# A scan ahead of statistics, a bias addition behind an output, a transposition behind its block's last up product, and an end finished bank by bank

## The chip, the cores and the metric

The kernel runs on all 8 cores of one Trainium2 chip. Each core works on its own part of the input, with the same program and no traffic between cores. On a core, five engines each follow an instruction list in order: TensorE (PE in the profile, with PEld for its weight loads), VectorE (DVE), ScalarE (ACT), GpSimd (POOL) and SyncE (SP, which issues the DMAs). They meet through semaphores alone: an instruction may wait until a counter has a value, and everything behind it on its engine then waits too. The metric is the device time of the slowest core in microseconds (us). Three runs of the kernel before gave 212.06, 213.3 and 238.25 us; their median is 213.3 us.

## The reference, cut to what matters

```python
x = x + _L0_attn_ref(_layernorm(x), ...)
#   sig = sigmoid(x @ W_ret + b_ret); ret = scan over tokens of 0.5 * sig + 0.5 * carry
#   h   = layernorm(x + ret) * s1 + bias1
#   out = layernorm(h + gelu_tanh(h @ W1 + b1) @ W2 + b2) * s2 + bias2
x = x + _L0_ffn_ref(_layernorm(x), ...)
#   g   = gelu(x @ ternary(W_fc))
#   out = layernorm(g) * ln_w + ln_b, then @ ternary(W_proj)
```

The input is 16 x 1024 x 256, so that a core has two sequences of 1024 tokens of width 256. The inner width of both layers is 1024. The scan runs over the tokens of a sequence.

## The kernel before, in words

A core works through four blocks (0 to 3; block 3 is LAST) of 512 tokens, two per sequence. A block goes through a first layer (the gates, the scan, W1 and W2; its result is x1) and a second layer (the normalised x1 is x2; then W_fc and W_proj in ternary form; its result is y, which is stored). Each layer has eight chunks of 128 of the 1024 inner columns. Per chunk, PE makes an up product into one of four PSUM banks (`ring`), ACT applies GELU in place and writes a high f16 part, DVE writes the low f16 part from bank and high part, and PE makes the down product, which adds up over the chunks in two banks (`acc`, for block 2's second layer `front`). PE runs the up product of a chunk three chunks ahead of the down product.

The order of the whole program is written by hand: `step(k)` on each engine is the first layer of block k, with pieces of the neighbouring blocks placed at chunk numbers (the constants at the top of the file, `..._AT`). In `step(1)`, the first layer of block 1 runs with block 2's gates and scan and block 0's x1 and x2; the second half of `step(1)` is block 0's second layer. `step(2)` and `step(3)` follow, and `second_layers` are blocks 1, 2 and LAST in the second layer.

The names that the change touches:

- Block 0's x1 is made by DVE (`first_normalised`, L1005 and L1012): two rounds of four instructions, the second of which reads `x_bias` of block 0. POOL makes `x_bias` of block 1 (`first_bias`, L430) once block 0's root is out, then two selection patterns (`pick_rows`, L470), and then waits for the statistics of block 0's x1 to make its x2 (`x2_out`, the root L362 and L367). Behind this POOL multiplies and adds a residual of block 1 (`residual`, L449 and L451) and normalises block 2's `xhat`.
- DVE also makes the ternary weights in halves: `ternary` (L853) reads the raw weights and ACT's comparison (`below`), both in SBUF. The fourth half and block 0's `x2T_lo` (L905) come last in block 1's first layer; PE's first up product of block 0's second layer waits for `x2T_lo`.
- `part_products` and `part_rows_out` on PE (L1277, L1284, L1285) make two rows from the ternary W_proj that block 0's output needs; DVE copies between them (`copy_parts`, L858) and behind them (`ternary_rows`).
- In a second layer, the layernorm over 1024 inner columns needs sums of g and of its square. DVE adds each chunk of g (`add_gates`, L971). ACT squares each chunk into one of five buffers (`squares`, L640), and POOL adds the buffers (`add_square`, L439). A square may be written only when the one that used its buffer five squares ago has been added: this is the wait on `sq_added` (`square_home` gives the buffer). `totals` (L1254) then sums over partitions on PE; for block 1 and LAST the last square isn't added but multiplied on its own. From the totals come the mean, the variance (`gate_means`, `variance_g`), POOL's root (`gate_roots`), `centre` (L947), and the output (`finish_out`, L960), which SP stores.
- LAST's x2 is normalised by POOL during block 2's second layer; PE transposes it into the two `acc` banks once block 1's outputs have left them, ACT makes its high part (`high_parts`, L584) and DVE its low part (`low_parts`, L905). PE's first up product of LAST waits for the low part.

Of the kernel before, what the change touches and what calls it, by code (L numbers as in the profile page):

```python
# [59 lines left out]
X2T_SECOND_AT, X2T_LOW_AT = {1: 3, 2: 6}, {1: 3, 2: 5}  # L60
VARIANCE_AT, CENTRE_AT, OUT_AT = 1, 2, {2: (3, 3), 3: (3,)}
OUT_FIRST_AT = (1, 2)
PARTS_AT = 6


def preln_retention_ffn_ternary_kernel(nc, x, W_ret, W1, W2, W_fcT, W_projT, columns, b_rows, out):
# [12 lines left out]
    with ExitStack() as ctx:  # L79
# [160 lines left out]
        down2, centred, y_ready = sem("down2"), sem("centred"), sem("y_ready")  # L240
        x0_first = sem("x0_first")
# [33 lines left out]
        def squares_added(b):  # L275

            return FC - 2 if b in (1, LAST) else FC - 1

# [57 lines left out]
        def _(pool):  # L336
# [161 lines left out]
            def first_layers():  # L498
# [5 lines left out]
                inverse_root("z", 0)  # L504
                first_bias(1)
                pick_rows()
# [68 lines left out]
        def _(act):  # L575
# [158 lines left out]
        def _(dve):  # L734
# [167 lines left out]
            def low_parts(b, dst_hi, dst_lo, hi_done, lo_done, banks=transposed_to()):  # L902
                for m in range(KC):
                    dve.wait_ge(hi_done, nth(b, KC, m + 1))
                    dve.tensor_tensor(dst_lo[:, m], banks[m], dst_hi[:, m], ALU.subtract).then_inc(lo_done, 1)  # L905
# [57 lines left out]
            def add_gates(b, c):  # L963
# [7 lines left out]
                dve.tensor_tensor(total, ring[c % NG][:], total, ALU.add).then_inc(g_added, 1)  # L971

# [43 lines left out]
            def second_layers():  # L1016

                for b in TAIL:
                    for c in range(FC):
                        if (b, c) == (LAST, FC - 1):  # L1020
                            add_gates(b, c)
                        low_gates(b, c)
                        if c > 0 and (b, c) != (LAST, FC - 1):
# [15 lines left out]
                        if c == X2T_LOW_AT.get(b):  # L1039
                            low_parts(b + 1, *x2T[(b + 1) % 2], x2_hi, x2_lo, transposed_to(b + 1 == LAST))  # L1040
# [7 lines left out]
            def step(k):  # L1048
# [4 lines left out]
                for c in range(FC):  # L1053
# [6 lines left out]
                    if c == GATES_AT and gates_in(k):  # L1060
# [23 lines left out]
                if k == 1:  # L1084
                    for c in range(FC):
# [5 lines left out]
                        if c == XHAT_AT:  # L1091
                            low_parts(k + 1, xhT_hi, xhT_lo, xh_hi, xh_lo)
                        if c == PARTS_AT:
# [37 lines left out]
        def _(pe):  # L1131
# [109 lines left out]
            def totals(b, n):  # L1241
# [4 lines left out]
                else:  # L1246
                    pe.wait_ge(sq_added, sq_count(b, squares_added(b)))
                    if squares_added(b) < FC - 1:
# [9 lines left out]
            def down_second(b, c):  # L1258
# [10 lines left out]
                if c == FC - 1:  # L1269
# [92 lines left out]
            def second_layers():  # L1362

                chunks = [(b, c) for b in TAIL for c in range(FC)]
                for n in range(EARLY, len(chunks) + LAG2):
# [7 lines left out]
                    if n >= LAG2:  # L1373
# [11 lines left out]
                    if n < len(chunks):  # L1385
                        b, c = chunks[n]
                        if c == 0:
                            pe.wait_ge(x2_lo, nth(b, KC, KC))
                            up_second(b, c)
                        if c == X2T_SECOND_AT.get(b):  # L1390
                            pe.wait_ge(x2_ready, nth(b + 1, 1, 1))
                            transposes(x2, x2_transposed, transposed_to(b + 1 == LAST), 1 if b + 1 == LAST else None)
# [70 lines left out]
```

## Time and profile before

| what | value |
| --- | --- |
| profiled execution, slowest core's time | 212.93 us |
| its span (core 3, first to last instruction) | 210.8 us |
| spans of the eight cores | 208.4 to 210.8 us |
| mean granted TensorE clock of the cores | 0.974 to 0.982 |
| busy: PE, DVE, POOL, ACT | 90%, 77%, 78%, 69% |
| chain that ended last: PE, DVE, ACT, DMA, POOL | 56%, 25%, 8%, 3%, 3% |

Busy shares are averages over stages with different limits, so that none of them says what the time hangs on. The chain that ended last is followed back from the last instruction, at each step to what released it. The timeline lists instructions of an engine by start and duration, with the idle time before them and what ended it in square brackets; rows that follow each other with the same form are merged. L numbers are lines of the kernel before.

### The profile page before, as it was taken

What the parts mean: (1) busy time and instruction counts of PE and PEld (TensorE: products, weight loads), DVE (VectorE), ACT (ScalarE), POOL (GpSimd) and SP (SyncE); (2) the same over time, 40 slices, a digit from 0 to 9 for tenths busy, and PEclk for the clock granted to TensorE, in tenths of its full rate; (3) what the DMA queues carried; (4) which work ended last, traced back from release to release, by engine and by line L of the source; (5) the groups of instructions that cost most, each with busy time, mean ns of one, the idle gap of its engine ahead of it and who ended that gap; (6) DMA issues with size and microseconds to landing.
All of it is one profiled execution on the core that took longest, in us unless ns stands there. A gap on an engine that the chain in (4) does not pass through costs nothing.

```text
span 210.8 us, 3579 instructions; the slowest of 8 cores (208.4 to 210.8 us)
## 1 busy us (share of the span) xinstructions
PE 189.0 (90%) x1288; PEld 130.0 (62%) x1288; DVE 162.9 (77%) x377; ACT 145.7 (69%) x228; POOL 165.5 (78%) x196
## 2 busy tenths in 40 slices
PE   1169999999999799999999999999999999799980
PEld 0146844667765467756765778566866685577760
DVE  1379869999599999799289574956298769978954
ACT  2158869967499745999376472855699998689800
POOL 3316929979984599877999989899979997998960
PEclk9999979999999999999999999999999999999975
DMA  6899600200003000000000000030000000200112
GB/s 135 243 307 288 202 0 0 82 22 2 0 0 100 2 0 0 5 0 0 0 3 0 0 3 0 0 103 0 0 2 5 0 2 3 99 0 3 50 50 100
DMA packets 7553, 9.54 MB, mean 45 GB/s; under 512 B 496, under 2 KB 6896, under 8 KB 7536
## 3 DMA queue, kind: packets, MB, share of 16 engines
q1 hardware_dynamic: 7392, 9.31, 14.7%
q8 instruction: 10, 0.16, 0.4%
q10 hardware_dynamic: 144, 0.02, 0.1%
q14 instruction: 7, 0.06, 0.1%
HBM read 7.22 MB, written 2.10 MB: 44 GB/s over the span
## 4 chain that ended last, share of the span: by engine, by line
PE 56%; DVE 25%; ACT 8%; DMA 3%; POOL 3%; issue 2%; SPq 0%; DVEq 0%; POOLq 0%; ACTq 0%
PE acc L1160 21%; PE ring L1160 20%; PE front L1160 4%; DMA wret_raw<-L_attn_W_ret_dram 3%; PE front L1254 3%; PE front L1142 3%; DVE g1T_lo L1056 2%; ACT g2T_hi L683 2%; DVE ret L911 2%; DVE w_lo L844 2%; ACT ring L623 2%; DVE acc L947 2%; DVE qproj L853 1%; DVE x L1005 1%; ACT square L640 1%
## 5 line engine op out<-in xcount | busy, mean ns | idle before, releaser
L651 ACT ACTIVATE ring<-ring,b_full,w_scale 128x512 f32<-128x512 f32 x32 | 24.0, 749 | 24.2 <-PE ring L1160 24.2
L439 POOL TENSOR_TENSOR work<-work,square 128x512 f32<-128x512 f32 x26 | 32.9, 1268 | 4.7 <-ACT square L640 2.6
L1160 PE MATMUL acc<-w_hi,g1T_hi 128*128 128x256 f16 x128 | 34.9, 273 | 0.4 <-DVE thr L829 0.4
L1160 PE MATMUL acc<-w_lo,g1T_hi 128*128 128x256 f16 x128 | 34.9, 273 | 0.0
L1160 PE MATMUL acc<-w_hi,g1T_lo 128*128 128x256 f16 x128 | 34.9, 273 | 0.0
L1056 DVE SCALAR_TENSOR_TENSOR g1T_lo<-ring,part_inv,g1T_hi 128x512 f16<-128x512 f32 x32 | 23.3, 736 | 9.4 <-ACT g1T_hi L655 9.4
L978 DVE SCALAR_TENSOR_TENSOR g2T_lo<-ring,gate_col,g2T_hi 128x512 f16<-128x512 f32 x32 | 23.8, 743 | 5.4 <-ACT square L640 3.1
L1160 PE MATMUL ring<-xhT_hi,w_hi 128*128 128x512 f16 x64 | 24.3, 379 | 0.0
L1160 PE MATMUL ring<-xhT_hi,w_lo 128*128 128x512 f16 x64 | 24.3, 379 | 0.0
L623 ACT ACTIVATE ring<-ring 128x512 f32<-128x512 f32 x32 | 19.1, 597 | 6.3 <-PE ring L1160 6.3
L1160 PE MATMUL acc<-qproj,g2T_hi 128*128 128x256 f16 x96 | 22.5, 276 | 0.3 <-DVE g2T_lo L978 0.3
L683 ACT ACTIVATE g2T_hi<-ring,gate_col 128x512 f16<-128x512 f32 x32 | 22.0, 687 | 1.1
L655 ACT ACTIVATE g1T_hi<-ring,part_inv 128x512 f16<-128x512 f32 x32 | 22.0, 687 | 1.0
L1160 PE MATMUL acc<-qproj,g2T_lo 128*128 128x256 f16 x96 | 22.5, 277 | 0.0
L1160 PE MATMUL ring<-xhT_lo,w_hi 128*128 128x512 f16 x64 | 19.2, 379 | 0.0
L971 DVE TENSOR_TENSOR work<-ring,work 128x512 f32<-128x512 f32 x28 | 19.0, 679 | 0.1
L640 ACT ACTIVATE square<-ring 128x512 f32<-128x512 f32 x28 | 16.5, 590 | 0.0
L1160 PE MATMUL ring<-w_raw,qfc 128*128 128x512 f16 x64 | 15.9, 379 | 0.4 <-DVE w_raw L905 0.4
L1160 PEld LDWEIGHTS acc<-w_hi,g1T_hi 128*128 128x128 f16 x128 | 12.5, 98 | 4.5 <-issue 0.9
L1160 PEld LDWEIGHTS acc<-w_lo,g1T_hi 128*128 128x128 f16 x128 | 12.5, 98 | 3.7
L1160 PEld LDWEIGHTS acc<-w_hi,g1T_lo 128*128 128x128 f16 x128 | 12.5, 98 | 1.4
L1160 PE MATMUL ring<-x2T_hi,qfc 128*128 128x512 f16 x32 | 12.1, 379 | 0.3 <-DVE x2T_lo L905 0.3
(224 smaller groups left out, 482.7 us busy)
## 6 DMA issues: line engine op xcount, KB each, us to landing
x_in<-x_dram SPq DMA_DIRECT2D x3, 512.0 KB, 4.7
out_dram<-y SPq DMA_DIRECT2D x6, 256.0 KB, 2.3
w_raw<-L_attn_W_dram SPq DMA_DIRECT2D x1, 1024.0 KB, 9.6
x<-L_attn_W_dram SPq DMA_DIRECT2D x1, 1024.0 KB, 13.7
wfc_raw<-L_ffn_W_fc_dram SPq DMA_DIRECT2D x1, 1024.0 KB, 16.9
wproj_raw<-L_ffn_W_proj_dram SPq DMA_DIRECT2D x2, 512.0 KB, 15.9
rows<-rows_dram SPq DMA_DIRECT2D x1, 640.0 KB, 13.7
x_in<-x_dram SPq DMA_DIRECT2D x2, 256.0 KB, 3.6
```

The source lines that it names most:

```text
L439: pool.tensor_tensor(total, total, square[:, square_home(b, c)], ALU.add).then_inc(sq_added, 1)
L623: act.activation(g[:], g[:], ACT.Gelu, scale=1.0 / NORM_SCALE).then_inc(gelu2, 1)
L640: act.activation(dst, ring[c % NG][:], ACT.Square).then_inc(squared, 1)
L651: act.activation(g[:], g[:], ACT.Gelu_apprx_tanh, bias=b1_full[:, c:c + 1], scale=w1_scale[:, 0:1]).then_inc(gelu1, 1)
L655: act.activation(g1T_hi[:, c], g[:], ACT.Copy, scale=part_inv[:, S_GELU:S_GELU + 1])\
L683: act.activation(g2T_hi[:, c], ring[c % NG][:], ACT.Copy, scale=gate_col[:, c:c + 1])\
L971: dve.tensor_tensor(total, ring[c % NG][:], total, ALU.add).then_inc(g_added, 1)
L978: dve.scalar_tensor_tensor(g2T_lo[:, c], ring[c % NG][:], gate_col[:, c:c + 1], g2T_hi[:, c], ALU.mult, ALU.subtract).then_inc(g2_lo, 1)
L1056: dve.scalar_tensor_tensor(g1T_lo[:, c], ring[c % NG][:], part_inv[:, S_GELU:S_GELU + 1], g1T_hi[:, c], ALU.mult, ALU.subtract).then_inc(g ...
L1142: last = pe.transpose(banks[m][:, t * P:(t + 1) * P], src[:, t, m * P:(m + 1) * P], ident[:])
L1160: mm = pe.matmul(dst, lhsT, rhs, start=first and n == 0, stop=last and n == len(parts) - 1, **kw)
L1254: last = pe.matmul(totals_of(b, n)[:, t:t + 1], part[:, t * P:(t + 1) * P], ones[:, 0:1], start=(j == 0), stop=(j == len(parts_of) - 1))
```

## The change

It has four parts. (1) In block 1's first layer, DVE runs block 2's scan at chunk 2 and the statistics of block 0's x1 at chunk 3, the other way round than before; ACT's last comparison for the ternary weights goes from chunk 3 to chunk 4, behind the tanh of the gates; POOL makes the selection patterns first and `x_bias` of block 1 only once block 0's x1 is there. (2) In block 0's second layer, the two halves of `xhT_lo` go to two chunks on DVE, and the two PE products for the ternary rows go one chunk later. (3) The transposition of the last x2 goes from behind the down product of block 2's chunk 3 to behind the up product of its chunk 7; with it go ACT's high part (behind chunk 7's g2T_hi instead of chunk 6's) and DVE's low part (ahead of chunk 5's `add_gates` instead of behind it). In block 1's second layer the transposition goes ahead of a down product. (4) At the end, ACT writes LAST's last square into a PSUM bank, DVE adds it (`add_last_square`), the sums of g go to PE ahead of those of the squares and into another bank, and `centre` starts on the first bank when its down products are done.

```diff
-X1_FIRST_AT, STAT1_FIRST_AT, STATX1_AT, X2T_FIRST_AT = 1, 2, 7, 7
+X1_FIRST_AT, SCAN_FIRST_AT, STAT1_FIRST_AT, STATX1_AT, X2T_FIRST_AT = 1, 2, 3, 7, 7
-BELOW_AT = {(0, 3): (0, 0), (0, 7): (0, 1), (1, 1): (1, 0), (1, 3): (1, 1)}
+BELOW_AT = {(0, 3): (0, 0), (0, 7): (0, 1), (1, 1): (1, 0), (1, 4): (1, 1)}
-X2T_SECOND_AT, X2T_LOW_AT = {1: 3, 2: 6}, {1: 3, 2: 5}
+X2T_SECOND_AT, X2T_LOW_AT = {1: 3, 2: 7}, {1: 3, 2: 5}
-PARTS_AT = 6
+PARTS_AT = 7
 ...
+            if (b, n) == (LAST, 0):
+                return ring[1][:, 0:TILES]
 ...
                 inverse_root("z", 0)
+                pick_rows()
+
+                pool.wait_ge(x1_ready, 1)
                 first_bias(1)
-                pick_rows()
 ...
+                elif added_by_vector(b) and c == FC - 1:
+
+                    dst = ring[0][:]
+                    act.wait_ge(g_added, nth(b, FC - 1, NG))
+                    act.wait_ge(g2_lo, nth(b, FC, NG + 1))
 ...
-                dve.wait_ge(down2, nth(b, 1, 1))
                 for t in range(TILES):
+                    if t == 0 or b == LAST and t == 2:
+                        dve.wait_ge(down2, b + 1 + t // 2)
 ...
+            def add_last_square():
+
+                dve.wait_ge(squared, nth(LAST, FC, FC))
+                dve.wait_ge(sq_added, sq_count(LAST, squares_added(LAST)))
+                total = g_sum[LAST % 2][:, 1]
+                dve.tensor_tensor(total, ring[0][:], total, ALU.add).then_inc(sq_last, 1)
 ...
                             add_gates(b, c)
+                            add_last_square()
                         low_gates(b, c)
+                        if b + 1 == LAST and c == X2T_LOW_AT[b]:
+                            low_parts(LAST, *x2T[LAST % 2], x2_hi, x2_lo, transposed_to(True))
                         if c > 0 and (b, c) != (LAST, FC - 1):
                             add_gates(b, c)
 ...
-                    if c == GATES_AT and gates_in(k):
+                    if c == (SCAN_FIRST_AT if k == 1 else GATES_AT) and gates_in(k):
                         scan(k + 1)
 ...
+                        if c in (XHAT_AT, XHAT_AT + 1):
+                            low_parts(k + 1, xhT_hi, xhT_lo, xh_hi, xh_lo, chunks=(c - XHAT_AT,))
 ...
                             if done == LAST:
 
+                                pe.wait_ge(g2_lo, nth(LAST, FC, NG + 2))
+                            totals(done, 0)
+                            if done == LAST:
                                 pe.wait_ge(y_ready, nth(LAST - 1, TILES, 2))
                                 totals(LAST, 1)
-                            totals(done, 0)
+                        if n < len(chunks) and chunks[n][1] == X2T_SECOND_AT.get(chunks[n][0]):
+                            b = chunks[n][0] + 1
+                            pe.wait_ge(x2_ready, nth(b, 1, 1))
+                            transposes(x2, x2_transposed, transposed_to(b == LAST), 1 if b == LAST else None)
                         down_second(done, c_done)
```

Three places show how instructions move. The first is DVE in block 1's first layer, behind block 0's x1 (`x`); `g1T_lo` are low parts of chunks 2 to 4, `bn` and `mv` the statistics of x1, `ret` the scan of block 2, `qproj` a ternary half. Before:

```order
L1012 SCALAR_TENSOR_TENSOR x<-x,rstd_z,x_bias 128x256 x3
L1056 SCALAR_TENSOR_TENSOR g1T_lo<-ring,part_inv,g1T_hi 128x512 [waits g1_hi]
L878 BN_STATS bn<-x 128x6 [waits x1_ready]
L878 BN_STATS bn<-x 128x6 x3
L873 BN_AGGR mv<-bn 128x2 [waits bn_done_1]
L873 BN_AGGR mv<-bn 128x2 x3
L1056 SCALAR_TENSOR_TENSOR g1T_lo<-ring,part_inv,g1T_hi 128x512 [waits g1_hi]
L911 SCALAR_TENSOR_TENSOR ret<-halves,front 128x512 [waits tanh_ready] x2
L1056 SCALAR_TENSOR_TENSOR g1T_lo<-ring,part_inv,g1T_hi 128x512 [waits g1_hi]
L853 SCALAR_TENSOR_TENSOR qproj<-wproj_raw,thr,work 128x1024 [waits below_done1]
```

The same place in the change:

```order
L1034 SCALAR_TENSOR_TENSOR x<-x,rstd_z,x_bias 128x256 x3
L1081 SCALAR_TENSOR_TENSOR g1T_lo<-ring,part_inv,g1T_hi 128x512 [waits g1_hi]
L925 SCALAR_TENSOR_TENSOR ret<-halves,front 128x512 [waits tanh_ready] x2
L1081 SCALAR_TENSOR_TENSOR g1T_lo<-ring,part_inv,g1T_hi 128x512 [waits g1_hi]
L892 BN_STATS bn<-x 128x6 [waits x1_ready]
L892 BN_STATS bn<-x 128x6 x3
L887 BN_AGGR mv<-bn 128x2 [waits bn_done_1]
L887 BN_AGGR mv<-bn 128x2 x3
L1081 SCALAR_TENSOR_TENSOR g1T_lo<-ring,part_inv,g1T_hi 128x512 [waits g1_hi]
L867 SCALAR_TENSOR_TENSOR qproj<-wproj_raw,thr,work 128x1024 [waits below_done1]
```

The scan has changed places with the statistics; nothing is added or dropped, and the ternary half follows the same steps as before.

The second is ACT in block 2's second layer, chunks 5 to 7 (`ring1` to `ring3`): GELU in place, the high part g2T_hi, the square; `w1_raw<-acc` are the two high parts of the last x2's transposition. Before:

```order
L623 ACTIVATE ring2<-ring2 128x512 [waits up2]
L683 ACTIVATE g2T_hi<-ring2,gate_col 128x512 [waits gelu2]
L584 ACTIVATE w1_raw<-acc0 128x512 [waits x2_transposed]
L584 ACTIVATE w1_raw<-acc1 128x512 [waits x2_transposed]
L640 ACTIVATE square<-ring2 128x512 [waits sq_added]
L623 ACTIVATE ring3<-ring3 128x512 [waits up2]
L683 ACTIVATE g2T_hi<-ring3,gate_col 128x512 [waits gelu2]
```

The same place in the change:

```order
L632 ACTIVATE ring2<-ring2 128x512 [waits up2]
L697 ACTIVATE g2T_hi<-ring2,gate_col 128x512 [waits gelu2]
L654 ACTIVATE square<-ring2 128x512 [waits sq_added]
L632 ACTIVATE ring3<-ring3 128x512 [waits up2]
L697 ACTIVATE g2T_hi<-ring3,gate_col 128x512 [waits gelu2]
L593 ACTIVATE w1_raw<-acc0 128x512 [waits x2_transposed]
L593 ACTIVATE w1_raw<-acc1 128x512 [waits x2_transposed]
```

The square of chunk 6, with its wait for POOL (`sq_added`), the GELU and the high part of chunk 7 now stand ahead of the two high parts of x2.

The third is DVE at the very end, from the last `add_gates` (`work<-ring3`) on, in the change:

```order
L986 TENSOR_TENSOR work<-ring3,work 128x512 [waits squared,g_added]
L993 TENSOR_TENSOR work<-ring0,work 128x512 [waits sq_added,squared]
L1000 SCALAR_TENSOR_TENSOR g2T_lo<-ring3,gate_col,g2T_hi 128x512 [waits squared]
L975 SCALAR_TENSOR_TENSOR y<-front1,g_back,wproj_raw 128x256 [waits centred,x1b_ready,gback_ready]
L975 SCALAR_TENSOR_TENSOR y<-front1,g_back,wproj_raw 128x256
L943 TENSOR_SCALAR neg_mean_g<-ring1 128x4 [waits g_totals]
L945 SCALAR_TENSOR_TENSOR mean2<-ring1,neg_mean_g 128x4 [waits g_means]
L952 SCALAR_TENSOR_TENSOR mean_sq<-front0,mean2 128x4 [waits g_means,sq_totals]
L962 SCALAR_TENSOR_TENSOR acc0<-cs_row,neg_mean_g,acc0 128x256 [waits down2,g_means]
```

Against the kernel before, the row of L993 (the last square's addition) is new, and the sums come from `ring1` and `front0` instead of `front0` alone.

## Rows read from the trace of the kernel before

**Rows 1.** Busy time by stretch: stretch, PE, PEld, DVE, ACT, POOL (x instructions), PEclk, DMA, GB/s.

```profile
104.00:128.00 24.00, 24.00 (x169) 16.78 (x169) 17.25 (x39) 13.41 (x20) 22.49 (x24) 1.00 0.00 1
176.00:184.00 8.00, 6.77 (x50) 4.56 (x48) 8.00 (x17) 6.54 (x12) 7.39 (x10) 1.00 0.19 66
```

**Rows 2.** Chain that ended last, block 1's first layer: start us, us, engine, tile, line.

```profile
63.27 3.02 DVE x L1005 x4
66.31 1.67 DVE x L1012 x4
...
73.89 1.19 DVE qproj L853
...
79.43 1.84 DVE qproj L853
...
83.17 1.05 PE ring L1160 x4
```

**Rows 3.** Timeline of POOL, block 1: start us, us, engine, line, operation, [idle before].

```profile
62.39 2.35 POOL L430 TENSOR_TENSOR x_bias<-x_in,rows 128x1024 f32<-128x1024 f32 x1
...
70.46 0.19 POOL L357 TENSOR_SCALAR var_eps<-mv 128x4 f32<-128x4 f32 x1 [4.86 <-DVE mv L873]
...
77.82 2.36 POOL L451 TENSOR_TENSOR h_res<-h_res,rows 128x1024 f32<-128x1024 f32 x1
80.27 1.04 POOL L357 TENSOR_SCALAR var_eps_h<-mv_h 128x4 f32<-128x4 f32 x1
```

**Rows 4.** Timeline of POOL: block 0's x2, and block 2's xhat.

```profile
72.18 3.25 POOL L367 TENSOR_SCALAR x<-x,neg_mean,rstd 128x256 f32<-128x256 f32 x4
...
82.84 2.17 POOL L367 TENSOR_SCALAR xhat<-hs,neg_mean_h,rstd_h 128x256 f32<-128x256 f32 x4
```

**Rows 5.** Line L1005 on DVE: duration ns min/median/max, first and last start us.

```profile
L1005 DVE SCALAR_TENSOR_TENSOR x<-z,mv_z,rows x4: 474/504/1835, 63.2 to 65.8; 128x256 f32<-128x256 f32 x4
```

**Rows 6.** Timeline of PE, block 0's second layer.

```profile
87.08 1.04 PE L1142 MATMUL front<-ident,xhat 128*128 128x128 f32 x8
...
94.53 0.28 PE L1160 MATMUL acc<-qproj,g2T_hi 128*128 128x256 f16 x1 [0.34 <-DVE g2T_lo L978]
...
99.58 0.67 PE L1284 MATMUL front<-w_raw 128*128 128x256 f32 x2 [0.53 <-DVE w_raw L858]
```

**Rows 7.** Timeline of ACT, POOL, DVE and PE round the last x2's transposition.

```profile
179.90 2.69 POOL L439 TENSOR_TENSOR work<-work,square 128x512 f32<-128x512 f32 x2
...
180.68 1.09 ACT L584 ACTIVATE w_raw<-acc 128x512 f16<-128x512 f32 x2 [1.32 <-PE acc L1142]
181.65 0.61 ACT L640 ACTIVATE square<-ring 128x512 f32<-128x512 f32 x1
...
182.77 1.27 DVE L905 TENSOR_TENSOR w_raw<-acc,w_raw 128x512 f16<-128x512 f32 x2
183.37 0.59 ACT L640 ACTIVATE square<-ring 128x512 f32<-128x512 f32 x1
184.10 1.90 PE L1160 MATMUL ring<-w_raw,qfc 128*128 128x512 f16 x8 [0.41 <-DVE w_raw L905]
```

**Rows 8.** Timeline of DVE and POOL, the end.

```profile
199.21 1.44 DVE L971 TENSOR_TENSOR work<-ring,work 128x512 f32<-128x512 f32 x2
...
201.23 0.87 DVE L960 SCALAR_TENSOR_TENSOR y<-front,g_back,wproj_raw 128x256 f32<-128x256 f32 x2
203.26 0.16 DVE L929 TENSOR_SCALAR neg_mean_g<-front 128x4 f32<-128x4 f32 x1 [1.17 <-PE front L1254]
...
204.75 1.66 DVE L947 SCALAR_TENSOR_TENSOR acc<-cs_row,neg_mean_g,acc 128x256 f32<-128x256 f32 x4 [0.86 <-PE acc L1160]
206.62 1.66 DVE L960 SCALAR_TENSOR_TENSOR y<-acc,g_back,w_raw 128x256 f32<-128x256 f32 x4 [0.20 <-DVE acc L947]
...
205.45 0.30 POOL L425 TENSOR_SCALAR g_back<-rstd_g,gate_back 128x4 f32<-128x4 f32 x1
```

**Rows 9.** Chain that ended last: PE at the end.

```profile
200.65 2.57 PE front L1254 x24
```

More of the change, by code:

```diff
@@ L240, in preln_retention_ffn_ternary_kernel @@
         down2, centred, y_ready = sem("down2"), sem("centred"), sem("y_ready")
+        sq_last = sem("sq_last")
         x0_first = sem("x0_first")
@@ L277, in squares_added, with added_by_vector @@
             return FC - 2 if b in (1, LAST) else FC - 1
+        def added_by_vector(b):
+            return b == LAST
         def sq_count(b, c):
@@ L900, in normalise, with low_parts @@
                 last.then_inc(done, 1)
-            def low_parts(b, dst_hi, dst_lo, hi_done, lo_done, banks=transposed_to()):
-                for m in range(KC):
+            def low_parts(b, dst_hi, dst_lo, hi_done, lo_done, banks=transposed_to(), chunks=range(KC)):
+                for m in chunks:
                     dve.wait_ge(hi_done, nth(b, KC, m + 1))
@@ L1038, in second_layers @@
                                     finish_out(b - 1, j)
-                        if c == X2T_LOW_AT.get(b):
-                            low_parts(b + 1, *x2T[(b + 1) % 2], x2_hi, x2_lo, transposed_to(b + 1 == LAST))
+                        if b == 1 and c == X2T_LOW_AT[b]:
+                            low_parts(b + 1, *x2T[(b + 1) % 2], x2_hi, x2_lo)
                 finish_out(LAST - 1, 1)
@@ L1090, in step @@
                             statistics_z(k)
-                        if c == XHAT_AT:
-                            low_parts(k + 1, xhT_hi, xhT_lo, xh_hi, xh_lo)
-                        if c == PARTS_AT:
+                        if c in (XHAT_AT, XHAT_AT + 1):
+                            low_parts(k + 1, xhT_hi, xhT_lo, xh_hi, xh_lo, chunks=(c - XHAT_AT,))
+                        if c == PARTS_AT - 1:
                             copy_parts()
@@ L1246, in totals @@
                 else:
-                    pe.wait_ge(sq_added, sq_count(b, squares_added(b)))
-                    if squares_added(b) < FC - 1:
+                    if added_by_vector(b):
+                        pe.wait_ge(sq_last, 1)
+                    else:
+                        pe.wait_ge(sq_added, sq_count(b, squares_added(b)))
+                    if squares_added(b) < FC - 1 and not added_by_vector(b):
                         pe.wait_ge(squared, nth(b, FC, FC))
@@ L1268, in down_second @@
                                   first=c == 0 and t % 2 == 0, last=c == FC - 1, skip_group_check=True)
-                if c == FC - 1:
+                    if c == FC - 1 and t == (1 if b == LAST else TILES - 1):
+                        mm.then_inc(down2, 1)
+                if (b, c) == (LAST, FC - 1):
                     mm.then_inc(down2, 1)
@@ L1379, in second_layers @@
                             if done == LAST:
+                                pe.wait_ge(g2_lo, nth(LAST, FC, NG + 2))
+                            totals(done, 0)
+                            if done == LAST:
                                 pe.wait_ge(y_ready, nth(LAST - 1, TILES, 2))
                                 totals(LAST, 1)
-                            totals(done, 0)
+                        if n < len(chunks) and chunks[n][1] == X2T_SECOND_AT.get(chunks[n][0]):
+                            b = chunks[n][0] + 1
+                            pe.wait_ge(x2_ready, nth(b, 1, 1))
+                            transposes(x2, x2_transposed, transposed_to(b == LAST), 1 if b == LAST else None)
                         down_second(done, c_done)
[L1385 to L1392, printed above, removed]
+                    if n < len(chunks) and chunks[n][1] == 0:
+                        b = chunks[n][0]
+                        pe.wait_ge(x2_lo, nth(b, KC, KC))
+                        up_second(b, 0)
             pe.wait_ge(constants, 1)
```

## The prediction, made before the changed kernel had run

> **What bounds the kernel now.** I read the busy time by stretch first, then the chain that ended last, then the timelines round the places that the change touches. From 104 us to 163 us PE has no idle time (the stretch of 24 us shown has 24.00 busy, the next two are as full), so there the kernel is PE's work, and whatever PE gains or loses ahead of it is passed on whole [rows 1]. At three places PE waits for others. From 63.27 to 83.13 the chain lies on DVE without a break; PE waits at its end for DVE's x2T_lo and starts block 0's second layer at 83.17 [rows 2]. From 176 to 184 PE has only 6.77 of 8 us, and DVE all 8: PE starts LAST's up products at 184.10, behind DVE's low part of x2 [rows 1, 7]. At the end DVE waits 1.17 us for PE's totals and 0.86 us for its last down products [rows 8]. I work each out against the profiled execution's own 212.93 us (span 210.8 us); the median of the runs shown, 213.3 us, is 0.4 us above it.
>
> **Part 1, block 1's first layer.** The first of the four instructions of L1005 takes 1835 ns where the least of them takes 474 ns, and ends when POOL's x_bias (62.39 to 64.74) has ended: both read two operands from SBUF, and DVE's waited [rows 3, 5]. With x_bias behind x1, L1005 takes what L1012 takes for the same shapes, 1.67 us instead of 3.02: **1.35 us gained** on a chain without a gap [rows 2]. Behind it the change only permutes steps, and the reordered comparison on ACT ends well before the third ternary half wants its data. x_bias then runs on POOL beside a low part and the scan, which read one operand from PSUM; POOL was idle there for 4.86 us [rows 3]. I cost it at nothing; its load of x goes out some 4 us later, and the moments that want it come behind x2T_lo.
>
> What the gain meets next is POOL's residual. The ternary half at 79.43 took 1.84 us instead of the 1.19 of the one at 73.89, because h_res ran until 80.18: it ended 1.08 us after h_res [rows 2, 3]. In the change the statistics of x1 come behind the scan, so POOL's root begins later. The third ternary half starts at 73.89 - 1.35 = 72.54, one low part after the statistics, in the middle of POOL's root, whose three instructions took 1.72 us (70.46 to 72.18) [rows 2 to 4]. Whichever of ternary half and root goes first, POOL normalises x2 only when both are over, at about 74.8; at the undisturbed 2.17 us that is 77.0 [rows 4], and the first half of the residual (2.35, as its second) runs to 79.4 [rows 3]. The fourth ternary half arrives at 79.43 - 1.35 = 78.1 (at 79.1 if the root went first), waits for 79.4 and ends at 80.5; low part and x2T_lo (81.26 to 83.13 before, 1.87 us) end at 82.35, and PE starts at 82.4. **Of 1.35 us, 0.8 us is left.** Bounds: 1.35 if the half waits no longer than before, -1.6 if POOL keeps the port for both halves of the residual (below). I take 0.8, because the row at 79.43 shows DVE going ahead at the first end of a POOL instruction.
>
> The Trainium skill (SBUF — State Buffer, Who interferes with whom) states that a DVE instruction with two SBUF inputs contends with a GpSimd instruction that reads SBUF, and that the second one to issue blocks fully until the first is done. The 1835 ns of L1005 agree. The rule speaks against the change as well as for it: by it the residual's first half blocks a ternary half whole, which gives the 0.8 us, while pricing that half at the 1.84 us of its own row would give the 1.35 us.
>
> POOL pays for the fourth ternary half: its second residual instruction starts at 80.5 instead of 77.82, ends at 82.85 instead of 80.18, and from the end of the blocked var_eps_h (81.31) to xhat (85.01) were 3.70 us [rows 3, 4]. The new var_eps_h ends at 83.1, since no ternary half is left to block it, xhat at 86.8. PE's transposes of it, at 87.08 before, come at 86.3 [rows 6]: **0.5 us lost**. I cost POOL's lateness after that at nothing: its 22.49 of 24 us leave it 1.5 us to make up in [rows 1].
>
> **Part 2, block 0's second layer.** PE waited 0.34 us (0.46 from its previous end) for g2T_lo and 0.53 us (0.68) for the copy of the ternary rows [rows 6]. With half of xhT_lo behind chunk 3's low part that low part comes 0.6 us earlier, and with the products one chunk later the copy is done before they want it: 1.14 us of idle time goes. What is late next: DVE's two copies of the finished rows end some 0.2 us after the last down product, and the totals wait for them. **0.95 us gained**; bounds 0.4 (only the first wait goes) and 1.15.
>
> **Part 3, the last x2.** The up product of chunk 7 now fills PE's wait for x2, and that looks like a gain: DVE's low part (1.27 us) could start at 182.2, ahead of an addition of 0.6, instead of 182.77 [rows 7]. But ACT now has the square of chunk 6 ahead of x2's high part, and that square writes the buffer of block 2's chunk 1 (five squares ago). POOL adds chunk 1 only after normalising the last x2: the first addition starts at 179.90 and takes half of 2.69, to 181.25 [rows 7]. Before, ACT met this wait at 181.65, behind the high part, and it cost nothing. Now ACT stands still from 179.36 (180.68 less its idle 1.32) to 181.25; square, GELU and high part of chunk 7 take 1.72 us (181.65 to 183.37), so x2's high part starts at 182.97 instead of 180.68, its halves are done at 183.5 and 184.05. DVE, behind chunk 5's low part, has nothing it may do from 182.2, and ends the second low half at 184.05 + 0.1 + 0.64 = 184.8 instead of 184.04. PE starts LAST at 184.9: **0.8 us lost**. DVE's two chunks left over (four instructions, some 2.6 us) still fit ahead of LAST's first low part. Bounds: 0.6 gained if ACT isn't held up, 1.4 lost if what DVE is late by reaches PE whole. I take 0.8, as the wait is a count in the code and both its ends are rows. The move in block 1's second layer swaps two pieces of PE work whose inputs are there: nothing.
>
> **Part 4, the end.** Per engine, in the times of before. DVE has its second addition done at 200.6, adds the last square (half of 1.44) until 201.3, and makes the last low part until 201.95 and block 2's last outputs (0.87) until 202.8 [rows 8]. PE is free of the other down products at 200.65 [rows 9]; the sums of g take a third of the 2.57 us of all 24 products, 0.85 us, to 201.5, and the sums of squares now as much, to 202.35; the last down products follow, their first bank well before 203.4. So DVE no longer waits for either: mean and variance start at 202.8 instead of 203.26, centre, for which they took 0.63 us (204.75 less the wait of 0.86), at 203.45 instead of 204.75, with no pause in the middle. The root's end at 205.75 was 2.5 us behind the mean's start; now it is at 205.3, and centre's at 205.1. The outputs start at 205.35 instead of 206.62 [rows 8]: **1.25 us gained**. Bounds: 0, if the added instruction holds the last low part, PE and the output up, and 1.6, if PE were never waited for and the root too came earlier.
>
> **The sum.** 0.8 - 0.5 + 0.95 - 0.8 + 1.25 = 1.7 us: 212.93 - 1.7 = **211.2 us**.
>
> **The rivals.** (a) Part 3 does what its words say: ACT isn't held, x2's low part comes at 183.45, and 0.6 us is gained instead of 0.8 lost: 209.8 us. For it: DVE's 8 us of 8 in that stretch leave a gain there to be had. Against it: POOL's addition cannot start before 179.90. It is right if ACT shows no idle time of over 1 us ahead of chunk 6's square. (b) Slower: POOL keeps the port. If at 79.4 the residual's second half goes ahead of the waiting ternary half, this waits another 2.4 us, to 81.8; PE starts at 84.75 instead of 83.17, and only the stall for xhat is saved: 211.2 + 2.4 - 0.5 = 213.1 us, slower than before by 0.2. It decides if h_res's second half starts less than 0.1 us after the first while a ternary half waits. Against it: at 64.74 and 80.18 DVE went ahead [rows 3, 5]. (c) The end gives nothing, because the added instruction takes on DVE what PE saves: 212.5 us. Against it: the 2.0 us that DVE waits there [rows 8].
>
> **Chances and numbers.** The forecast with its own spread of some 0.8 us to each side has 0.62, (a) 0.14, (b) 0.11, (c) 0.13. The range from 209.2 to 213.3 takes in all the cases, (a) and (b) with some tenths for a run's own scatter, and leaves out combinations (part 1 whole and part 3 free: 208.8). 2% is 4.3 us, about what a measurement of this kernel can tell from no change. All the gains at their upper bounds with part 3 free come to 4.7 us, which I give 0.05; over 2% slower would take more than twice the loss of (b): 0.03. Within 2%: 0.92.
>
> **What would show it.** L1005 at some 1.7 us; a ternary half of about 2.3 us behind the first residual instruction; PE's first product of block 0's second layer 0.8 us earlier; no wait for the ternary copy. An idle time of ACT of some 1.9 us ahead of block 2's square of chunk 6, put down to POOL, and PE's start of LAST 0.8 us later against its own previous stage. At the end, centre with no wait for PE. I would be wrong if ACT isn't held up in part 3, if POOL or DVE meet each other elsewhere between 66 and 83, or if DVE's end doesn't set the last output.

## The result, and the profile after

Three runs of the changed kernel took 211.94, 209.99 and 209.61 us, the first of them the profiled one; before, 212.06 and 213.3 us (the 238.25 us was a disturbed run and stands in no comparison). The ratio is **0.9889 (95% interval 0.9845 to 0.9934)**: 2.4 us faster, within 2%. Five more rounds later gave 0.9859 (0.9824 to 0.9895), about 3.0 us. The forecast was 211.2 us against 212.93, a ratio of 0.992.

The two profiled executions differ by 1.0 us only. The view of the cores (span, mean granted TensorE clock) of the changed kernel shows why:

```profile
core 3: 206.4 us, clock 0.988
core 4: 210.1 us, clock 0.985
...
die 0 (median of its cores): 205.9 us, clock 0.988
die 1 (median of its cores): 207.6 us, clock 0.983
```

Core 4 lies 2.5 us above the median of its die: its block 0's x1 starts at 64.54 us, that of core 3 before at 63.19, and this lateness arises ahead of the first place that the change touches. So I compare **stages**, the time between two starts on the same core. They repeat within 0.07 us on all eight cores, except in the two rows that have two lengths:

| stage, from start to start (us) | forecast | before | change |
| --- | --- | --- | --- |
| A: DVE's x1 of block 0 to PE's first up product of block 0's second layer | -0.8 | 19.98; 21.77 on cores 1, 2, 4, 5 | 18.98 |
| B: from there to PE's transposes of block 2's xhat | +0.5 | 3.91 | 4.32 |
| C: from there to block 3's first up product | -0.95 | 43.81 | 42.90 |
| block 3's first layer and block 1's second | 0 | 34.05 | 34.05 |
| D: block 2's first up product, second layer, to LAST's | +0.8 | 19.16 | 20.12 |
| E: LAST's first up product to DVE's centring | -1.25 | 20.14; 20.66 to 20.82 on cores 0, 3, 6, 7 | 19.19 |
| centring to the end of the last output | 0 | 3.53 | 3.53 |
| whole, on core 3 | -1.7 | 145.09 | 143.07 |

Every stage has the sign that was forecast, and at its shorter length before a size within 0.3 us of it; what was not foreseen stands in the two rows with two lengths. The chain of the changed kernel, core 4 (start us, us, engine, tile, line), has these steps for A and B:

```profile
64.62 1.59 DVE x L1027 x4
66.24 1.67 DVE x L1034 x4
...
73.84 2.08 POOL rstd L369
...
78.17 2.33 POOL h_res L456
...
80.57 3.21 POOL h_res L458
...
85.59 2.17 POOL xhat L374 x4
...
87.81 1.09 PE front L1167 x8
```

L1027 takes 1.6 us where [rows 2] has 3.02. But the chain now leaves DVE for POOL, which [rows 2] does not have: root, residual and xhat, up to the transposes that PE waits for. The timeline of the same core shows the port, for which DVE and POOL hold each other up, on DVE's side, and PE behind it (the bracket is idle time before and its releaser):

```profile
79.27 2.30 DVE L867 SCALAR_TENSOR_TENSOR qproj<-wproj_raw,thr,work 128x1024 f16<-128x1024 f32 x1
83.49 0.39 PE L1185 MATMUL ring<-x2T_hi,qfc 128*128 128x512 f16 x1 [1.19 <-DVE x2T_lo L919]
```

The ternary half arrives at 79.27, stands until the first residual instruction ends at 80.50, and runs about 1.1 us; POOL's second one takes 3.21 instead of 2.36 us [rows 3]. Round the last x2, the timeline (POOL, ACT, DVE, PE) answers [rows 7]:

```profile
179.88 9.72 POOL L446 TENSOR_TENSOR work<-work,square 128x512 f32<-128x512 f32 x7
181.18 0.60 ACT L654 ACTIVATE square<-ring 128x512 f32<-128x512 f32 x1 [1.84 <-POOL work L446]
183.50 1.29 DVE L919 TENSOR_TENSOR w_raw<-acc,w_raw 128x512 f16<-128x512 f32 x2 [1.27 <-ACT w_raw L593]
184.85 1.90 PE L1185 MATMUL ring<-w_raw,qfc 128*128 128x512 f16 x8 [1.51 <-DVE w_raw L919]
```

ACT stands still for 1.84 us ahead of the square of chunk 6, released by POOL's first addition; behind it DVE and then PE wait, each for the one before. And the end, DVE, which answers [rows 8]:

```profile
203.36 0.15 DVE L943 TENSOR_SCALAR neg_mean_g<-ring 128x4 f32<-128x4 f32 x1
...
204.04 1.67 DVE L962 SCALAR_TENSOR_TENSOR acc<-cs_row,neg_mean_g,acc 128x256 f32<-128x256 f32 x4
205.91 1.66 DVE L975 SCALAR_TENSOR_TENSOR y<-acc,g_back,w_raw 128x256 f32<-128x256 f32 x4 [0.20 <-POOL g_back L432]
```

The waits of 1.17 and 0.86 us for PE are gone; the last output now waits 0.20 us for POOL's root.

### The profile page after: what moved, and what is told of

Read it like the earlier page. It is cut to its first block, busy times and chain, and to the rows that moved or that the text cites. A ratio compares the mean times of both kernels' runs of the same rounds, so it can differ in the third digit from the quotient of the medians.

```text
span 210.1 us, 3568 instructions; the slowest of 8 cores (205.4 to 210.1 us)
## 1 busy us (share of the span) xinstructions
PE 188.2 (90%) x1280; PEld 129.1 (61%) x1280; DVE 163.2 (78%) x378; ACT 145.8 (69%) x228; POOL 165.0 (79%) x196
## 4 chain that ended last, share of the span: by engine, by line
PE 55%; DVE 17%; POOL 10%; DMA 8%; ACT 3%; issue 3%; SPq 1%; DVEq 0%; POOLq 0%
PE acc L1185 21%; PE ring L1185 21%; DMA x<-L_attn_W_dram 8%; PE front L1185 4%; DVE w_lo L858 3%; PE front L1167 2%; PE front L1282 2%; POOL x L374 2%; DVE g2T_lo L1000 2%; POOL h_res L458 2%; POOL rstd L369 1%; DVE work L986 1%; DVE bn L892 1%; PE acc L1178 1%; DVE y L975 1%
## 5 line engine op out<-in xcount | busy, mean ns | idle before, releaser
L654 ACT ACTIVATE square<-ring 128x512 f32<-128x512 f32 x27 | 15.9, 589 | 1.8 <-POOL work L446 1.8
L437 POOL TENSOR_TENSOR x_bias<-x_in,rows 128x1024 f32<-128x1024 f32 x4 | 10.4, 2600 | 3.7 <-DVE x L1034 3.7
```

The source lines that it names most:

```text
L437: pool.tensor_tensor(x_bias[:, b % 2], x_in[:, b % 2], over_tiles(bias2_row), ALU.add)\
L654: act.activation(dst, ring[c % NG][:], ACT.Square).then_inc(squared, 1)
```

## The experiments

Lengths are those of the stages above; each was the same on the eight cores of a profile unless two are given.

**1. x_bias alone.**

```diff
 (before)
                 inverse_root("z", 0)
-                first_bias(1)
                 pick_rows()
+                pool.wait_ge(x1_ready, 1)
+                first_bias(1)
```

> The kernel before with x_bias of block 1 behind x1, and nothing else of the change. Stage A runs from the first instruction of block 0's x1 on DVE to PE's first up product of block 0's second layer: 19.98 us before (21.77 on the four cores whose clock fell in it), 18.98 in the change. My theory (DVE waits for the operand port that POOL's x_bias holds): the first four instructions take 1.6 to 1.7 us instead of 3.02, and since the statistics stay ahead of the scan, POOL's root comes 1.35 us earlier too and the fourth ternary half meets the residual as it did before, so that the whole 1.35 us is left: A 18.6, and from there to the transposes of block 2's xhat 3.91 as before. PE's wait for the scan falls from 1.5 to 0.2 us, and no core's clock falls in the stage. Rival (the scan's move makes the gain): A stays near 20.0, because PE and the later steps wait for the scan and what x1 gains is lost at the ternary halves.

Measured: A 18.65 and B 3.91 on all cores: the whole 1.33 us, and nothing back. PE waited 0.32 us for the scan, and the clock fell on no core in A, so that the rival falls. D was 19.38 instead of 19.16 (taken up below). E was 20.14 as before on six cores, and 21.23 and 21.32 on the two whose clock fell in it.

**2. The scan's move alone.**

```diff
 (the change)
-                pick_rows()
-
-                pool.wait_ge(x1_ready, 1)
                 first_bias(1)
+                pick_rows()
```

> The changed kernel with x_bias of block 1 back in its old place, ahead of x1; the scan stays ahead of the statistics. My theory: the first four instructions of x1 take 3.0 us again, and the statistics, later by low part and scan, push POOL's root, x2 and residual back, so that the fourth ternary half waits longer than before (2.2 to 2.4 us instead of 1.84): A is 20.3, with B (from there to the transposes of xhat) 4.3. Yet PE no longer waits for the scan in the middle of the stage, and no core's clock falls there. Rival: the scan's place is what gains, A is 19.0 as in the whole change.

A was 20.39 on four cores and 20.94 on the others, B 4.32. The two lengths come from where x_bias starts. The timeline of core 1 (DVE, then POOL), one of the cores with 20.94:

```profile
59.94 3.64 DVE L1025 SCALAR_TENSOR_TENSOR x<-z,mv_z,rows 128x256 f32<-128x256 f32 x4
59.70 2.35 POOL L437 TENSOR_TENSOR x_bias<-x_in,rows 128x1024 f32<-128x1024 f32 x1
```

POOL's x_bias starts 0.24 us ahead of x1 here (0.80 on core 0), so that x1 waits nearly all of it: the four instructions take 3.64 us. Before, the same two starts occur, 0.80 on the cores with A at 19.98 and 0.23 on those with 21.77. So where x_bias starts alike and the clock holds in both, the scan's move makes A 0.41 us longer (20.39 against 19.98), and it adds the stall in B; on the other four cores A is 0.83 us shorter than before (20.94 against 21.77), as PE no longer waits for the scan and the clock holds. The rival (A 19.0) falls. Against experiment 1 and the change: x_bias behind x1 brings 1.33 us, and the scan's move (with the comparison's, which was not run apart) takes 0.33 of it in A and 0.41 in B.

**3 and 4. The wait in part 3: a sixth buffer, and the part undone.** The first takes the wait away, the second the part.

```diff
 (the change, experiment 3)
-SQ = 5
+SQ = 6
-        square = sb("square", [P, SQ, TOK])
+        square = sb("square", [P, SQ - 1, TOK])
+        def square_bank(n):
+            return square[:, n] if n < SQ - 1 else wfc_raw[:, 0, 0:TOK]
 ...
```

> The changed kernel with a sixth buffer for the squares (a piece of the raw W_fc weights, which nothing reads by then), so that the square of block 2's chunk 6 need not wait for POOL's addition of chunk 1. Stage D runs from PE's first up product of block 2's second layer to that of LAST: 19.16 us before, 20.12 in the change. My theory (ACT held up by POOL): ACT's idle time of 1.84 us ahead of that square goes, x2's high parts come right behind the transposes, DVE's low part starts some 1.3 us earlier, and D is 18.7 to 18.9. Rival (the up product of chunk 7 ahead of the transposes, or DVE's backlog, makes x2 late): ACT's wait goes, and D stays above 19.6. Behind it I expect the gain to reach the end nearly whole: from LAST's start to the last centring 19.2 to 19.6.

```diff
 (the change, experiment 4)
-X2T_SECOND_AT, X2T_LOW_AT = {1: 3, 2: 7}, {1: 3, 2: 5}
+X2T_SECOND_AT, X2T_LOW_AT = {1: 3, 2: 6}, {1: 3, 2: 5}
 ...
-                        if b + 1 == LAST and c == X2T_LOW_AT[b]:
-                            low_parts(LAST, *x2T[LAST % 2], x2_hi, x2_lo, transposed_to(True))
 ...
+                        if c == X2T_SECOND_AT.get(b):
+                            pe.wait_ge(x2_ready, nth(b + 1, 1, 1))
+                            transposes(x2, x2_transposed, transposed_to(b + 1 == LAST), 1 if b + 1 == LAST else None)
```

> The changed kernel with the third part undone: transposition, high part and low part of the last x2 where they were before. My theory: D is 19.16 us again instead of 20.12, and from LAST's start to the last centring stays at 19.2 to 19.4, so that the third part alone cost 0.8 to 1.0 us of the end. Rival (DVE's work sets the end whatever happens ahead): D is 19.16, but LAST's start to the centring grows to 20.1, and the part cost nothing.

Experiment 3: D 18.77, E 19.52. Experiment 4: D 19.37 (0.21 more than expected), E 19.19. The timeline of experiment 3, core 3 (ACT's square of chunk 6 and high parts of x2, then DVE's low part):

```profile
176.75 0.59 ACT L658 ACTIVATE square<-ring 128x512 f32<-128x512 f32 x1
178.88 1.07 ACT L597 ACTIVATE w_raw<-acc 128x512 f16<-128x512 f32 x2
179.67 1.27 DVE L923 TENSOR_TENSOR w_raw<-acc,w_raw 128x512 f16<-128x512 f32 x2
```

No bracket is left on any of the three: square, high parts and low part start without a wait, and with D at 18.77 the rival of experiment 3 falls. The hold-up cost 1.35 us in D, of which 1.02 reach the end; E is 0.33 longer. DVE isn't the cause of that, as the timeline shows (POOL, then DVE):

```profile
183.04 4.09 POOL L450 TENSOR_TENSOR work<-work,square 128x512 f32<-128x512 f32 x3
188.33 0.16 DVE L956 SCALAR_TENSOR_TENSOR mean_sq<-acc,mean 128x4 f32<-128x4 f32 x1 [0.91 <-PE acc L1286]
```

POOL ends block 2's additions at 187.13, which is 6.13 us behind LAST's start (181.00); in the change it is 4.74 us. PE's totals of the squares start just behind, and DVE waits 0.91 us for them instead of 0.58. From this mean square to the centring it is 12.19 us in both. The part as it stands costs 0.75 us against experiment 4. The rival of experiment 4, that DVE's work sets the end whatever happens ahead, falls.

**5. The old place of part 3, with the sixth buffer.** Both edits above together.

> The changed kernel with the third part undone and the sixth buffer for squares. In the change D was 20.12 us, with the buffer 18.77, with the third part undone 19.37. My theory: with x2's high part ahead of the square of chunk 6, as before, that square waits where it costs nothing, and the buffer brings nothing of its own: D 19.3 to 19.4, LAST's start to the last centring 19.2. So the third part is worth 0.3 us when the buffer is there (18.77 and 19.52 against these) and costs 0.75 when it isn't. Rival (the buffer frees ACT in any order): D is 18.9 or less.

D 19.37, E 19.19, as without the buffer, and the rival falls. So the later transposition is worth 0.27 us, and only when its square need not wait.

**6. The ternary half out of the way.** In the change, `ternary(1, 1)` goes behind block 0's first low part in the second layer; PE waits for it only at the down product of chunk 4.

```diff
-                           (1, 4): [lambda: ternary(1, 0)], (1, 6): [lambda: ternary(1, 1)]}
+                           (1, 4): [lambda: ternary(1, 0)]}
 ...
                         low_gates(k - 1, c)
+                        if c == 0:
+                            ternary(1, 1)
 ...
-                    pe.wait_ge(ternary_done, 4)
+                    pe.wait_ge(ternary_done, 3)
 ...
+                if (b, c) == (0, FC // 2):
+                    pe.wait_ge(ternary_done, 4)
```

> The changed kernel with only the fourth ternary half moved to behind block 0's first low part in the second layer. My theory (the port held by the residual): A falls from 18.98 to about 17.8; the residual's second instruction, no longer blocked for 0.85 us by the ternary half, takes 2.35 instead of 3.2 us, so that xhat comes 0.9 us earlier, but PE starts 1.2 us earlier too, and the stall for xhat grows: B is 4.5 to 4.8 instead of 4.33. Rival (POOL is late by its own work, not by the port): the residual still takes over 3 us and B is above 5.3.

A fell to 17.59, but B rose to 5.86: together 0.15 us worse than the change, where I had expected 0.7 to 1.0 better. The timeline of core 3 shows what I had left out (POOL, then DVE):

```profile
78.42 2.34 POOL L458 TENSOR_TENSOR h_res<-h_res,rows 128x1024 f32<-128x1024 f32 x1
...
82.58 3.22 POOL L374 TENSOR_SCALAR xhat<-hs,neg_mean_h,rstd_h 128x256 f32<-128x256 f32 x4
84.08 1.28 DVE L867 SCALAR_TENSOR_TENSOR qproj<-wproj_raw,thr,work 128x1024 f16<-128x1024 f32 x1
```

The residual is unblocked (2.34 instead of 3.2 us). But in its new place the half meets POOL's xhat, which takes 3.22 instead of 2.16 us, and PE waits 1.8 us for just that. So B came out as the rival had it, but not for its reason: POOL is late by the port, one instruction further on. The collision was moved, not removed.

**7. The end, taken apart.** In the change, the last square is added up by PE again.

```diff
         def added_by_vector(b):
-            return b == LAST
+            return False
 ...
                             add_gates(b, c)
-                            add_last_square()
```

> The changed kernel with LAST's last square added up by PE, as before, and not by DVE; sums of g first and centring bank by bank stay. From LAST's start to the last centring it is 19.19 us in the change; before, 20.14 where the clock was whole to the end, 20.66 to 20.82 where it fell. My theory: DVE is spared 0.6 us, but PE needs 8 more products (0.9 us) ahead of its last down products, and the mean square waits for them: 19.7 to 20.1, so that the addition on DVE earns most of what part 4 brought at a whole clock. Rival (DVE's own work sets the end): 18.6, and the added instruction cost 0.6 us.

E 20.08 on seven cores, 20.87 on the one whose clock fell in it; the rival's 18.6 falls. DVE waits for PE again (its centring in the timeline of core 3):

```profile
199.99 1.66 DVE L962 SCALAR_TENSOR_TENSOR acc<-cs_row,neg_mean_g,acc 128x256 f32<-128x256 f32 x4 [0.38 <-PE acc L1184]
```

So the added DVE instruction earns 0.89 of the 0.95 us of part 4 at a whole clock; the new order of the sums and the banks earn next to nothing (0.06) without it.

**8. The products for the ternary rows alone** (before, with `PARTS_AT = 7` and `copy_parts` kept in its place).

> The kernel before with the two products for the ternary rows one chunk later on PE and nothing else; xhT_lo stays in one piece. From the transposes of block 2's xhat to block 3's first up product it is 43.81 us before and 42.90 in the change. My theory (two separate waits of PE, 0.34 us for a low part behind xhT_lo, worth 0.4 us in all, and 0.53 us for the copy): the wait for the copy goes and that for the low part stays: 43.2 to 43.4. Rival: the low part's wait was only slack ahead of the copy, and the whole 0.9 us comes with this alone: 42.9.

C 43.35. PE's waits in that stretch (in total, times, longest) are down to one:

```profile
PE acc L1160 <- DVE g2T_lo L978: 0.3, 1, 0.3
```

Half of part 2's 0.91 us (0.46) is the copy; the other half is by subtraction the low part behind xhT_lo, the wait that is left here.

**9. A mended kernel.** The change with the scan, the statistics and the comparison back in their old order, and with the sixth buffer.

```diff
 (the change, with experiment 3)
-X1_FIRST_AT, SCAN_FIRST_AT, STAT1_FIRST_AT, STATX1_AT, X2T_FIRST_AT = 1, 2, 3, 7, 7
+X1_FIRST_AT, SCAN_FIRST_AT, STAT1_FIRST_AT, STATX1_AT, X2T_FIRST_AT = 1, 3, 2, 7, 7
-BELOW_AT = {(0, 3): (0, 0), (0, 7): (0, 1), (1, 1): (1, 0), (1, 4): (1, 1)}
+BELOW_AT = {(0, 3): (0, 0), (0, 7): (0, 1), (1, 1): (1, 0), (1, 3): (1, 1)}
```

> The changed kernel with the scan and the comparison back in their old places (statistics of x1 ahead of the scan; x_bias stays behind x1) and with the sixth buffer for the squares. My theory: the scan's move was the loss in part 1, so A is 18.65 us as with x_bias alone and B, from there to the transposes of block 2's xhat, 3.91 instead of 4.33; from those transposes to block 3's first up product 42.90 as in the change (part 2 earns its 0.9 us by itself); D 18.8 and LAST's start to the last centring 19.5, as with the sixth buffer. From x1 to the last output 141.3 us, 1.75 less than the change's 143.08. Rival: part 2's 0.9 us is only the stall of B made good again; then that stage is 43.3 and the sum 141.7 to 141.8.

A 18.67, B 3.91, C 42.87, D 18.75, E 19.54: 141.3 us from x1 to the last output, as worked out; part 2's gain is its own. What PE still waits for from 60 to 206 us (core 5, view of the waits) is 1.1 us in all:

```profile
PE front L1189 <- DVE g2T_lo L1004: 0.4, 2, 0.2
PE ring L1189 <- DVE x2T_lo L923: 0.4, 1, 0.4
PE front L1213 <- DVE ret L929: 0.3, 1, 0.3
```

**10. The mended kernel with the late ternary half.** Both edits.

> The kernel just described, and the fourth ternary half moved from block 1's first layer to behind block 0's first low part in the second layer (PE's wait for it goes to the first down product that reads it). My theory: the half's 1.99 us, of which 0.8 is the wait for POOL's residual, leave the chain that ends at x2T_lo, and A falls from 18.65 until PE itself sets it; in the change PE was idle for 1.19 us there with A at 18.98, so that A is about 17.8. Behind it DVE has one half more in a stretch in which it waited 0.94 us for ACT, so nothing is lost: 140.5 us from x1 to the last output. Rival: the half costs as much in the second layer as it cost here, because DVE sets block 0's second layer: the sum stays at 141.3 or more.

A 18.10, C 43.22: 141.1 us, 0.2 less than without, where 0.8 less was expected. A fell by 0.57, not 0.85, and C gave 0.35 of that back. In whole times the two can't be told apart: 207.31 to 208.04 us with the late half, 207.49 to 207.96 without.

**11. The change and the mended kernel, timed together in five rounds.**

> The changed kernel itself, timed again beside the kernel before and the mended one. From the stages: on a core whose clock stays whole it is 2.1 to 3.3 us shorter than before from x1 to the last output (143.08 against 145.1 to 146.4), so that the ratio should be 0.985 to 0.990. If the first ratio owed much to which core started late, it would come out above 0.993.

> The mended kernel (x_bias behind x1, scan as before, parts 2 to 4 as in the change, a sixth buffer for squares), timed in five rounds. From x1 to the last output it took 141.3 us, 1.8 less than the change and 3.9 to 5.1 less than before: the ratio to before should be 0.977 to 0.982, 0.008 below the change's. If the start of the slowest core sets the time, both ratios come out alike.

The change: 209.61 us median, 0.9859 (0.9824 to 0.9895), as expected. The mended kernel: 207.55 us, **0.9765 (0.9732 to 0.9798)**, just under the range that I gave it, and over 2% faster than before. Against the change it is 2.06 us, and the two do not overlap (207.27 to 208.04, 208.88 to 210.51). Its stages are those of experiment 9 (141.3 us).

## Why the prediction was right, and where it was off

At a whole clock the change saves 1.49 us from x1 to the last output (144.58 by the shorter lengths of before, 143.09 after), where the sum said 1.7. The closeness is in part luck: the five terms are off by +0.20, +0.09, -0.04, -0.16 and -0.30 us, which nearly cancel. Term by term:

- **Part 1, A: 0.8 forecast, 1.00 measured.** The mechanism is that of the sum: L1027 at 1.6 us, the fourth ternary half held until the end of the first residual instruction (2.30 us, "about 2.3"), DVE going ahead there. The Trainium skill (SBUF — State Buffer, Summary: rules for kernel authors) states that of a DVE instruction with two SBUF inputs and a GpSimd instruction that reads SBUF the second to issue blocks fully until the first is done; the 2.30, 3.64 and 3.22 us above agree, on either engine. Rival (b), POOL keeping the port for both halves, did not occur: the half ran between the two. The sum laid the loss of 0.55 us to the statistics that come behind the scan; experiment 1, which has them ahead of it, loses nothing, and the 0.2 us too much came from a first residual instruction that ended 0.2 us earlier after x1 than reckoned.
- **B: 0.5 lost forecast, 0.41 measured**, by the steps named: second residual instruction late, then xhat.
- **Part 2: 0.95 forecast, 0.91 measured**, half each from the two waits.
- **Part 3: 0.8 lost forecast; D grew by 0.96.** Undoing the part gives 0.75 back, so that the term was right to 0.05 us; ACT's idle time was 1.84 us against "some 1.9". Rival (a) fell, yet 0.27 of its 0.6 us is there once the buffer is. The other 0.2 us of D came with x_bias (experiment 1) and not with part 3; with x_bias back in its old place (experiment 2) D is 19.93 instead of 20.12. The trace has the trail, a pause of POOL ahead of block 1's last two additions which before did not have (experiment 1, timeline of POOL):

```profile
163.42 2.68 POOL L439 TENSOR_TENSOR work<-work,square 128x512 f32<-128x512 f32 x2 [0.46 <-ACT work L642]
```

 PE's totals of the squares then come 0.2 us later, DVE waits for them 0.2 us longer, and what it does behind them, the low part of the last x2 too, is 0.2 us later. A pause of 0.43 to 0.46 us stands there on all cores of every kernel that has x_bias behind x1, and on none of the three that have not (before, experiments 2 and 8). The instruction of ACT in the bracket can't be what it waited for, as it writes block 2's sum, and the square of chunk 5, which is added next, had been written 5 us before. Why POOL paused stays open; the prediction had put its lateness after B at nothing.
- **Part 4: 1.25 forecast, 0.95 measured at a whole clock, 1.47 on the core that I priced.** This term was mis-sized, by a reading: the 0.86 us of [rows 8] that DVE waited for PE's last products was read as PE's work, but on core 3 the granted clock fell just there; on core 1, where it had not, the same wait is 0.34 us. Against core 3 itself the term was 0.22 us too small, for a whole clock 0.30 too large. Before, core 3, busy time by stretch (stretch, PE, PEclk, DMA, GB/s):

```profile
202.00:204.00 2.00, 2.00 (x17) 0.86 0.38 131
204.00:206.00 2.00, 0.64 (x3) 0.50 0.00 0
```

 On the four cores with 20.14 it had not fallen yet; why it fell sooner on the others no run shows. The gain does not hang on LAST's lateness: experiment 4 has the same 19.19 with LAST 0.75 us earlier.

**What the forecast lacked are the four cores on which x1 waits longer for x_bias, and TensorE's clock behind that.** In the mean of the eight cores the stages sum to 145.77 us before and 143.09 after, 2.68 less. 0.90 of it is the longer A of four cores, 0.30 the longer E of four; without these it is the 1.49 above. Core 1 of before (DVE, POOL; stretches as above; then PE's timeline):

```profile
59.93 3.65 DVE L1005 SCALAR_TENSOR_TENSOR x<-z,mv_z,rows 128x256 f32<-128x256 f32 x4
59.70 2.35 POOL L430 TENSOR_TENSOR x_bias<-x_in,rows 128x1024 f32<-128x1024 f32 x1
```

```profile
68.00:70.00 2.00, 0.55 (x4) 1.00 0.00 0
70.00:72.00 2.00, 1.39 (x7) 0.70 0.00 0
72.00:74.00 2.00, 2.00 (x7) 0.50 0.00 0
```

```profile
69.50 0.44 PE L1184 MATMUL front<-ident,ret 128*128 128x128 f32 x2 [1.38 <-DVE ret L911]
70.61 1.41 PE L1184 MATMUL front<-ident,ret 128*128 128x128 f32 x6 [0.67 <-DVE ret L911]
```

x_bias starts 0.23 us ahead of x1 here, and 0.80 on core 3, so that x1's first four instructions take 3.65 us instead of 3.09, and all behind them, the scan too, is 0.56 us later. PE waited 1.38 and 0.67 us for the scan, the granted clock went from 1.00 to 0.50 (2.4 to 1.2 GHz), and A took 21.77 instead of 19.98 us. On core 3, whose clock held, PE waited 0.81 and 0.68 us:

```profile
72.19 0.44 PE L1184 MATMUL front<-ident,ret 128*128 128x128 f32 x2 [0.81 <-DVE ret L911]
```

With x_bias moved (experiment 1, core 1) the same stretches read:

```profile
68.00:70.00 2.00, 1.68 (x12) 1.00 0.31 109
70.00:72.00 2.00, 2.00 (x17) 1.00 0.00 0
```

The length of the first wait goes with the fall on every core. It was 1.37 to 1.39 us on eleven (four of before, seven of experiment 8), and the clock fell in A on all eleven; it was 0.81 to 0.83 us on five (the other four of before, one of experiment 8), and it fell on none. In the change and the nine other kernels the wait is 0.33 us or none, and it fell on none. The clock is not all of the 1.79 us: in experiment 2, where it held, the same later wait for x_bias makes A 0.55 us longer (20.94 against 20.39), which leaves some 1.2 us for the clock, as an estimate. I had put the wait for the scan at nothing, as PE caught up behind it on core 3, the only core I read.

## What to carry to other kernels

When a step is moved off a contended port, ask what else the same edit moves: x_bias alone gave 1.33 us and a whole clock in A, and the scan that went with it took 0.74 back by delaying POOL's inputs. A piece of work that is put ahead of a wait inherits what stands behind it; count buffers before filling a gap, since here one more buffer turned a loss of 0.75 us into a gain of 0.27. Read more than the slowest core: stages repeated to hundredths across cores, and the one that didn't, A, showed a longer wait for the port and a fallen clock that the slowest core hid.

## What the runs showed of the hardware

- A blocked instruction on POOL shows as a longer one, not as a later one: 3.21 us for 2.36 of work (h_res), 2.08 for 1.04 (the root), 3.22 for 2.16 (xhat).
- When POOL's instruction ended and its next followed while a DVE instruction was held, DVE went ahead in every case seen; behind the first residual instruction the ternary half ran another 1.07 us, and POOL's next one took 0.85 us longer (3.21 instead of 2.36).
- TensorE's granted clock fell (1.00 to 0.50) on some cores and not on others of the same program at the same place. The cores differed in how long PE had waited just before: 1.37 to 1.39 us on the eleven where it fell, 0.81 to 0.83 us on the five where it held.
